# One copy and one check for two count blocks, and a second row tile fetched by ScalarE

## What was changed

One copy and one check now take both blocks of a group, 2 x 392 columns in two PSUM banks, and wait for both. Their signal raises the count by two at once. ScalarE also fetches tile 2 of the last group of each period row by row, five rows a group, and GpSimd leaves that tile out, as it already does with tile 3. Two counters for the last tiles are merged into one to make room.

```diff
-        above = in_arena_win(WCOL // 2, bf16)
+        above = in_arena_win(WCOL, bf16)
...
+        rows_by_act = sb("rows_by_act", [P, D], f32)
...
+        BY_ACT = TPG - 2
+        ACT_ROWS = 5
...
-                    gather_group(0, idx_ready, it, u, SINGLE[2] if (r, u) == SINGLE[0:2] else TPG)
+                    gather_group(0, idx_ready, it, u, BY_ACT if (r, u) == SINGLE[0:2] else TPG)
...
+            def load_act_indices(t, r, u):
+
+                first, last = rows_at(r, u)[0], rows_at(r, u + U // 2 - 1)[1]
+                if first == last:
+                    return
+                act.load(act_rows[0:last - first], src_by_act[0:1, bass.ds(t * P + first, last - first)])
+
+            def load_act_rows(r, u):
+
+                for n in range(*rows_at(r, u)):
+                    row = act.snap(act_rows[n - rows_at(r, u - u % (U // 2))[0]], min_val=0, max_val=N - 1)
+                    act.dma_start(rows_by_act[n:n + 1, :], tables[0][bass.ds(row, 1), :]).then_inc(by_act_in, 16)
...
-                    for j in range(2):
-                        s = 2 * u + j
-                        act.wait_ge(win_mm, it(WPS, s + 3))
-                        if s % HW == 0:
-                            act.wait_ge(a_stored[s // HW], it(16, 16))
-                        act.sem_inc(copies_begun, 1)
-                        win = ps[:, 3 + j, 0:WCOL]
-                        act.activation(a_half[:, s // HW, :, (s % HW) * WD:(s % HW + 1) * WD],
-                                       win.rearrange("p (b d) -> p b d", d=WD), ACT.Copy, saturate=True)
-                        act.wait_ge(win_read, it(WPS, s + 2))
-                        act.activation(above[:, :], win, ACT.Relu, bias=neg_exact[:, 0:1],
-                                       accum_out=above_sum[:, bass.ds(it(WPS, s), 1)]).then_inc(win_read, 1)
+                    s = 2 * u
+                    act.wait_ge(win_mm, it(WPS, s + 4))
+                    if s % HW == 0:
+                        act.wait_ge(a_stored[s // HW], it(16, 16))
+                    act.sem_inc(copies_begun, 1)
+                    both = ps[:, 3:5, 0:WCOL]
+                    act.activation(a_half[:, s // HW, :, s % HW * WD:(s % HW + 2) * WD].rearrange("p b (j d) -> p j b d", j=2),
+                                   both.rearrange("p j (b d) -> p j b d", d=WD), ACT.Copy, saturate=True)
+                    act.wait_ge(win_read, it(WPS, s + 2))
+                    act.activation(above[:, :].rearrange("p (j c) -> p j c", j=2), both, ACT.Relu, bias=neg_exact[:, 0:1],
+                                   accum_out=above_sum[:, bass.ds(it(U, u), 1)]).then_inc(win_read, 2)
 
                     act.wait_ge(mm_done, it(U, U + u + 1))
                     copy_idx(it(ST, ST + u * TPG), u, idx_ready)
+                    if not isinstance(t, int):
+                        load_act_rows(r, u)
...
-                    gathered_rows = rows_single[:, :] if single and t == SINGLE[2] else rows[:, u, t, :]
+                    gathered_rows = rows[:, u, t, :]
+                    if single and t >= BY_ACT:
+                        gathered_rows = (rows_by_act if t == BY_ACT else rows_single)[:, :]
```

More of the change, by code:

```diff
@@ L153, in gnn_kernel @@
         start_i = sb("start_i", [P, WC], i32)
-        arena_win = sb("arena_win", [P, NW + WVIS * (P + WCOL) + WCOL // 2], f32)
+        arena_win = sb("arena_win", [P, NW + WVIS * (P + WCOL) + WCOL], f32)
         win_used = [0]
@@ L220, in gnn_kernel @@
         sums_a = arena_coef[0:H3W, 0:NBLK * P]
-        src_single = arena_coef[H3W + 15:H3W + 16, 0:PERIODS * P].bitcast(i32)
+        src_single, src_by_act = (arena_coef[H3W + 15:H3W + 16, n * PERIODS * P:(n + 1) * PERIODS * P].bitcast(i32)
+                                  for n in range(2))
         hid_c = [acc[:, 1, n * HIDB * HID:(n + 1) * HIDB * HID].rearrange("p (q c) -> p q c", c=HID)
@@ L349, in gnn_kernel @@
         singles_in = sem("singles_in")
+        by_act_in = sem("by_act_in")
         gathered = [sem(f"gathered{u}") for u in range(U)]
@@ L390, in gnn_kernel @@
         spare_loaded = [sem(f"spare_loaded{n}") for n in range(SPARE)]
-        last_loaded = [sem(f"last_loaded{n}") for n in range(FULLC)]
+        last_loaded = [sem(f"last_loaded{n}") for n in range(FULLC // 2)]
         tile_mm = sem("tile_mm")
@@ L497, in load_last @@
                           a_dram[c * CH + 1:(c + 1) * CH + 1, :, first:first + words].rearrange("h p n -> p h n")
-                          ).then_inc(last_loaded[n], 16)
+                          ).then_inc(last_loaded[n // 2], 16)
         @block.sync
@@ L571, in _ @@
                          ).then_inc(src_single_in, 16)
-            sp.wait_ge(src_single_in, 16)
+            sp.dma_start(src_by_act.rearrange("o (t e) -> o t e", e=P),
+                         src[0:PERIODS * P * SUB].rearrange("(o t n e) -> o t n e", o=1, n=P, e=SUB)[:, :, P - 2, :]
+                         ).then_inc(src_single_in, 16)
+            sp.wait_ge(src_single_in, 32)
             sp.wait_ge(table_stored, 48)
@@ L691, in _ @@
                 sp.wait_ge(rest_mm, 1)
-                for n in range(FULLC):
-                    sp.wait_ge(last_loaded[n], 16)
+                for n in range(FULLC // 2):
+                    sp.wait_ge(last_loaded[n], 32)
                 sp.dma_start(xb[:, 0:NBLK - 1, :], node_rows(x, 0, NBLK - 1)).then_inc(s_xb, 16)
@@ L917, in _, with rows_at @@
             act.reg_mov(step_no, 0)
+            act.wait_ge(src_single_in, 32)
+            act.wait_ge(table_stored, 48)
+            act_rows = [act.alloc_register(f"act_row{n}") for n in range(ACT_ROWS * U // 2)]
+            def rows_at(r, u):
+                first = min(P, (r * U + u) * ACT_ROWS)
+                return first, min(P, first + ACT_ROWS)
+            def load_act_indices(t, r, u):
[7 more added lines that the diff above has]
+                    act.dma_start(rows_by_act[n:n + 1, :], tables[0][bass.ds(row, 1), :]).then_inc(by_act_in, 16)
             def step(it, t, r):
                 for u in range(U):
+                    if u % (U // 2) == 0 and not isinstance(t, int):
+                        load_act_indices(t, r, u)
                     if t is not None and isinstance(t, int):
@@ L1483, in last_blocks @@
                 dve.wait_ge(win_read, NW + 2)
-                link(dve.tensor_reduce(faults[:, 1:2], above_sum[:, :], axis=AX, op=ALU.add))
+                link(dve.tensor_reduce(faults[:, 1:2], above_sum[:, 0:GROUPS], axis=AX, op=ALU.add))
                 link(dve.tensor_reduce(faults[:, 7:8], faults[:, 0:6], axis=AX, op=ALU.add))
@@ L1725, in multiply_tile @@
                 if q >= PAIRS:
-                    tile, arrived = last_tiles[q - PAIRS], last_loaded[q - PAIRS]
+                    tile, arrived = last_tiles[q - PAIRS], last_loaded[(q - PAIRS) // 2]
                 elif isinstance(t, int) and spare_place(q) is not None:
@@ L1759, in multiply_last @@
                 n = tiles_before(PERIODS) + q
-                once = q >= PAIRS or spare_place(q) is not None
-                multiply_tile(PERIODS, q, 16 if once else ring_loads(q), n if q else n + 1,
+                once = spare_place(q) is not None
+                multiply_tile(PERIODS, q, 32 if q >= PAIRS else 16 if once else ring_loads(q), n if q else n + 1,
                               LAST_BANKS[q % 2] if q < PAIRS else LATE_BANKS[q % 2])
@@ L1768, in rows_in @@
                     return it(tile_inc, tile_inc * (STEPS * k + 1) - (16 * PAD_TILES[u] if k or isinstance(t, int) else 0))
-                period = STEPS_A * tile_inc - 16
+                period = STEPS_A * tile_inc - 32
                 if k:
@@ L1773, in rows_in @@
                     return PERIODS * period + tile_inc - 16 * PAD_TILES[u]
-                return t * period + (tile_inc * (r + 1) - (16 if r == SINGLE[0] else 0))
+                return t * period + (tile_inc * (r + 1) - (32 if r == SINGLE[0] else 0))
             def wait_rows(it, k, u, t, r):
@@ L1781, in wait_rows @@
                     pe.wait_ge(singles_in, t * (16 * P) + 16 * P)
+                    pe.sem_inc(pe_waited, 1)
+                    pe.wait_ge(by_act_in, t * (16 * P) + 16 * P)
             def aggregate(k):
```

## What the kernel has to compute

```python
h = relu(layernorm(x))
msg = sum over b of (h[src] @ weight[b]) * w_comp[etype][:, b] * edge_weight
x = x + relu(segment_sum(msg, dst) + bias)
h = relu(layernorm(x))
# SAGE twice: mean over incoming edges of h[src], and again of the hidden rows
agg = segment_sum(h[src], dst); cnt = segment_sum(1, dst)
hid = relu(agg / max(cnt, 1) @ W1_l + b1 + h @ W1_r)
x = x + (segment_sum(hid[src], dst) / max(cnt, 1) @ W2_l + b2 + hid @ W2_r)
```

## Baseline

| | |
|---|---|
| median of 3 runs | 2220.28 us (2218.34 to 2225.28) |
| profiled execution | 2220.06 us, span 2218.2 us |
| granted TensorE clock, mean | 0.743 |
| GpSimd busy | 1505.6 us (68%) |
| VectorE busy | 1861.7 us (84%) |
| TensorE busy | 1459.0 us (66%) |
| ScalarE busy | 963.4 us (43%) |

### Profiler output for the unedited kernel

The page is one execution under the profiler, slowest core; times in us unless marked ns, Lnnn a source line. Parts: engine busy times, 40 slices in busy tenths (PEclk is TensorE's granted clock), DMA queues, the critical chain, the costliest instruction groups (busy, mean ns, idle before and its releaser), DMA issues.

```text
span 2218.2 us, 60277 instructions
## 1 busy us (share of the span) xinstructions
PE 1459.0 (66%) x11722; PEld 815.4 (37%) x11723; DVE 1861.7 (84%) x7351; ACT 963.4 (43%) x3121; POOL 1505.6 (68%) x1582
## 2 busy tenths in 40 slices
PE   1377676666665665666665666766656656668999
PEld 1233333333333333333333333333333333334665
DVE  8799988988988988988988988988989979988500
ACT  4255544544444444444444444544445435443100
POOL 3777777777777777777777777777777777772000
PEclk7566756756866857857857857867968868979999
DMA  6223232322323323323323324424424425439584
GB/s 192 72 70 75 69 72 63 84 55 70 86 63 75 84 72 80 85 64 90 86 72 86 90 72 98 99 61 102 110 62 106 109 63 114 109 72 226 205 330 144
DMA packets 433347, 218.36 MB, mean 98 GB/s; under 512 B 323963, under 2 KB 381743, under 8 KB 432643
## 3 DMA queue, kind: packets, MB, share of 16 engines
q1 hardware_dynamic: 227695, 120.23, 19.3%
q0 software_dynamic: 49968, 51.73, 10.4%
q10 hardware_dynamic: 155124, 40.15, 8.6%
HBM read 166.42 MB, written 46.30 MB: 96 GB/s over the span
## 4 chain that ended last, share of the span: by engine, by line
POOL 47%; issue 19%; PE 13%; DVE 10%; DMA 6%; DVEq 1%; ACT 1%; POOLq 1%; SPq 1%; ACTq 0%
POOL rows L736 47%; PE ps L1863 6%; DMA rows<-table,idx 5%; DVE arena_win L1330 3%; PE ps L1671 3%; DVE arena_win L1318 3%; PE ps L1689 2%; PE ps L1744 1%; PE ps L1872 1%; ACT arena_win L940 1%; DVE wts L1226 1%; DVE arena_coef L1355 1%; POOLq L734 0%; POOLq L732 0%; DVE hot L1407 0%
## 5 line engine op out<-in xcount | busy, mean ns | idle before, releaser
L736 POOL DMA_INDIRECT rows<-table,idx x1551 | 1487.5, 959 | 503.7 <-issue 448.7
L1318 DVE TENSOR_SCALAR arena_win<-ps,keys 128x128 bf16<-128x128 f32 x2352 | 796.1, 338 | 114.2 <-PE ps L1671 109.2
L1671 PE MATMUL ps<-arena_win 128*128 128x392 bf16 x2352 | 724.6, 437 | 204.9 <-DVE arena_win L1330 191.3
L937 ACT ACTIVATE edge_rows_f<-ps 128x392 fp8e4<-128x392 f32 x784 | 388.9, 496 | 1039.3 <-PE ps L1671 1014.1
L1330 DVE TENSOR_SCALAR arena_win<-iota_q,key_rel 128x392 bf16<-128x392 f16 x2352 | 774.2, 329 | 0.0
L1689 PE MATMUL ps<-wts,rows 128*64 128x48 f32 x6224 | 346.5, 268 | 404.3 <-DMA rows<-table,idx 349.1
L1689 PEld LDWEIGHTS ps<-wts,rows 128*64 128x64 f32 x6224 | 297.5, 179 | 608.0 <-issue 538.0
L940 ACT ACTIVATE arena_win<-ps,neg_exact 128x392 bf16<-128x392 f32 x784 | 456.9, 583 | 0.0
L1671 PEld LDWEIGHTS ps<-arena_win 128*128 128x128 bf16 x2352 | 218.4, 116 | 457.9 <-DVE arena_win L1330 180.2
L1226 DVE TENSOR_TENSOR wts<-hot,ps 128x384 f32<-128x384 f32 x392 | 211.5, 540 | 0.0
L1744 PE MATMUL ps<-node_rows_a,arena_rows 128*97 128x512 fp8e4 x542 | 167.6, 438 | 8.8 <-DVE arena_coef L1355 5.2
(11 more groups left out here) (197 smaller groups left out, 881.1 us busy)
## 6 DMA issues: line engine op xcount, KB each, us to landing
a_dram<-edge_rows_f SPq DMA_DIRECT2D x101, 392.0 KB
node_rows_a<-a_dram ACTq DMA_DIRECT2D x124, 256.0 KB
types<-types_dram SPq DMA_DIRECT2D x200, 128.0 KB
rows<-table,idx POOLq DMA_INDIRECT x1551
rows_single<-table SPq DMA_DIRECT2D x1536, 0.2 KB
keys<-keys_dram SPq DMA_DIRECT2D x784, 3.0 KB
arena_cols<-a_dram SPq DMA_DIRECT2D x4, 3136.0 KB, 11.2
acc<-a_dram SPq DMA_DIRECT2D x4, 3136.0 KB, 14.5
```

The source lines that it names most:

```text
L736: pool.indirect_dma_start(rows[:, u, t, :], None, tables[k], bass.IndirectOffsetOnAxis(ap=idx[:, u, t:t + 1].bitcast(u32), axis=0),).then_ ...
L937: act.activation(a_half[:, s // HW, :, (s % HW) * WD:(s % HW + 1) * WD], win.rearrange("p (b d) -> p b d", d=WD), ACT.Copy, saturate=True)
L1318: dve.tensor_scalar(row_hot[:, j, v, :], iota_l, keys[:, 2 * u + j, v, 1:2], None, ALU.is_equal)
L1671: ins = pe.matmul(ps[:, 3 + j, 0:WCOL], row_hot[:, j, v, :], col_hot[:, j, v, :], start=v == 0, stop=v == WVIS - 1)
```

## Expected

GpSimd's 5.0 us a group was taken to bound the old kernel, a ring near 5.1 us the new: about 35 us lost against 15 us freed. Forecast 2250 us, range 2203 to 2305.

## On the chip

New time over old: 1.0263, so slower.

The changed kernel takes 2280.11 us (median of 4 runs) against 2221.61 us (median of 4) for the kernel before: the ratio is 1.0263, with a 95% interval of 1.0245 to 1.028. It is slower by about 58 us.

The account below looks back on a forecast made before the run.

Parts of the forecast that it names:

- GpSimd sets the pace: Edge loop: GpSimd's 1551 gathers take 1.25 us each, about 5.0 us for a group of four, while TensorE has slack.
- 12 gathers of 1.25 us: GpSimd's path in the edge loop: one gather fewer in each of 12 periods takes 15 us off.
- The time named for the other side: Whole kernel: the gap is hidden, GpSimd still paces and it ends at 2205 us; chance of faster 0.34.
- The higher granted clock: TensorE: with tile products, a higher granted clock hides the gap, so the kernel ends at 2205 us; no separate size.
- a ring of 4.75 us: Each group: first block, products, second block, copy and check in series with two hand-overs, about 4.75 us.
- its extras: A step's block normalisation on ScalarE and types at its start add 0.2 to 0.4 us a group, giving near 5.1 us.
- the forecast's block of 0.92 us: TensorE: each of a group's two count blocks takes 0.92 us (724.6 over 784).
- The copy and check of both blocks: ScalarE: 392 more columns add 0.32 us to each operation, so copy and check go from 1.06 to 1.7 us.
- 384 groups x 0.1 us is about 35 us lost: Edge loop: near 5.1 us a group against the old 5.0 loses about 35 us, against 15 us GpSimd frees.
- the loading of indices: ScalarE's queue: the prediction gave no time for loading the row numbers of its fetches.
- priced the row fetches: ScalarE: issuing five row fetches a group takes some 1.9 us, mostly beside TensorE's work.

## Looking back

### Why the direction was right and the size was not

**The main cause.** Each of the two PSUM banks used to come free as soon as its own block was copied and checked, so ScalarE worked on one block while TensorE filled the other. Now both come free together, and TensorE's blocks and ScalarE's 1.72 us of copying and checking follow one another in a ring on every group. Joint copying alone, with GpSimd gathering as before, made the kernel 34.5 us slower (2254.45 against 2219.97 us); the row fetches alone, with separate copies, made it 13.8 us faster (2206.18). Copying the two blocks jointly or separately, with the fetches kept, is thus 2280.11 against 2206.18 us. TensorE's wait for the check rose from 6.5 to 476.5 us; with the row fetches alone it was 263.0 us and nothing was lost, so it is these times and not the wait that show the cause. The Trainium skill, "Perfetto Trace Analysis", section "Matmuls", advises to let independent matmul groups rotate through PSUM banks so that emptying one overlaps the next group's matmuls; these runs agree, with 2206.18 us where the rotation stays and 2280.11 us where it goes.

**Right: who paces before, and what the gathers are worth.** The prediction held that GpSimd sets the pace and that 12 gathers of 1.25 us are worth 15 us if nothing else binds. The row fetches alone gave 13.8 us of that. The time named for the other side, 2205 us, is about what the kernel takes without the ring (2206.18 us). The higher granted clock that was to help towards it did not come: it fell from 0.743 to 0.714.

**Right on average: the length of the ring.** The forecast was a ring of 4.75 us and with its extras about 5.1 us a group. The changed kernel took 5.20 us a group in steps 2 to 8 and 5.09 us in steps 9 to 48; joint copying alone, without the fetches and the loading of their row numbers, took 5.07 and 5.02 us. But the forecast's block of 0.92 us is a mean over two clock levels, and the ring was 5.25 us at a granted clock of 0.50 and 4.58 us at 1.00 (medians), so one number for all 384 groups is right by averaging. The copy and check of both blocks was put at 1.7 us and took 1.72 (0.82 us for the copy, 0.91 for the check, overlapping, and 0.20 for reading the sum). The Trainium skill, "ScalarE: Activation LUTs", section "What ACT_TABLE_LOAD costs", gives 0.833 ns for each element of an activation; the trace agrees, with (823 - 496) / 392 = 0.83 ns.

**Wrong: "384 groups x 0.1 us is about 35 us lost".** This term took GpSimd's 5.0 us a group as the old pace of every group. It was not: GpSimd starts gathering at 41.5 us and runs ahead before TensorE is through the first groups. Counted from the trace before (gathers begun, in groups, less groups whose products are done), it was 6.0 groups ahead of TensorE when the first group was done, 2.3 at 226 us and 1.0 at 300 us. While that lead was used up, a group took 4.60 us in the mean of steps 2 to 8. The ring does not use it up: in the changed kernel GpSimd stays about 5 to 7 groups ahead until its gathers end. So the first eight steps lost 40.4 us, 0.6 us a group and 6.8 us in step 1, and not 0.1 us a group. Part of the 0.6 us may be the lower granted clock of these steps (0.58 against 0.67), but not all: groups wholly at 0.50 went from 4.46 to 5.25 us there (medians). That joint copying alone lost 34.5 us, just the size of this term, is luck: it lost 34.2 us in the first eight steps and nothing in steps 9 to 48, where it took 5.02 us a group, as the kernel before did. The lead is also why the end moved by more than the gathers: GpSimd's last gather starts 39.0 us later (2051.5 against 2012.5 us), and TensorE's last products of the loop, which used to start 10.6 us behind it, start 31.7 us behind it (2083.20 us).

**Missing: the loading of indices.** This term, put at nothing, is what made the forecast loss too small. The prediction priced the row fetches and said that they run mostly beside TensorE's work, which is right, but left out that ScalarE must first load their row numbers into registers: 84 loads with a median of 2.08 us in its queue. With fixed row numbers, no loads and no register arithmetic the changed kernel took 2253.19 us, so these cost 26.9 us (25.3 us when each time is taken against the kernel before that ran beside it). They cost that only on the ring: with separate copies the loads were there as well, and the kernel was faster than before. The Trainium skill, "DMA: Bandwidth & Descriptors", section "Latency and other measured facts", gives about 0.6 us as the floor of such a load; the trace agrees, as the shortest of the 84 took 0.74 us. The median, 2.08 us, is nearly three times the shortest.

**In sum.** 34.5 us of joint release and 26.9 us of index loads make 61.4 us, close to the measured 58.5. The 15 us that GpSimd was to free do not appear in the changed kernel: without index loads it takes the same time (2253.19 us) as with the gathers put back and no fetches (2254.45 us).

**Open.** Why the index loads take 2.08 us in the middle, and 1.56 us with separate copies, was not tested. Nor was a kernel that releases the banks together but keeps two separate copies, which would part the joint release from the longer instruction. Nor was the granted clock held fixed, so its share in the loss stays open.

### What to carry to other kernels

Merging two evacuations into one instruction saves the consumer's overhead but turns two buffers into one when both are released together; add up the ring of producer and consumer before doing it, and set it against the pace that the kernel reaches when its slowest engine is ahead, not only against that engine's average. A kernel that is paced by one engine over most of its length can have a stretch at the start where a prefetched lead is used up, and a change that slows the other engines costs more there: here the whole 34.2 us of the joint release. Where one engine's queue holds loads and issues beside its own work, price register loads as well as the DMA issues that need them, and look for waits that keep later issues from running ahead.

### What the hardware showed that was not expected

One register load of up to 20 row numbers held ScalarE's queue for 0.74 to 2.42 us, with a median of 2.08 us; a row fetch took 0.23 us to issue. Row fetches issued from ScalarE's queue go out while it still runs earlier activations: in one turn of the changed kernel all five were issued between 1007.81 and 1009.60 us, during and just behind a copy and check that lasted from 1007.32 to 1009.04 us. With the check in two halves and one more wait inside it, four of the five moved behind it in one such turn, and that kernel was the slowest of all (2330.81 us).
